# An expert loop in 64-row array halves, with the next pair's gate/up ahead of the down projection

## The chip, the core and the metric

The kernel runs on one core of one Trainium2 chip. The metric is the device time of one execution in microseconds (us). TensorE is called PE, VectorE DVE, ScalarE ACT, GpSimd POOL and SyncE SP, as the profile calls them.

## What is computed

Two gated layers over x of shape (4, 256, 256), all in float32. The first layer multiplies a cumulative attention with a feed-forward gate whose weights are looked up in a table of 16 values. The second layer multiplies a channel attention with a mixture of experts, and the change touches only the routed experts of that mixture:

```python
x = hidden_states.reshape(-1, D)                 # 1024 tokens, D = 256
scores = jax.nn.softmax(x @ gate_w.T, axis=-1)   # 64 experts
topk_w, topk_idx = jax.lax.top_k(scores, TOP_K)  # 6 of 64 for each token
...
buf = jnp.zeros((E, C, D), x.dtype).at[se, pos_c].add(...)   # C = 192 slots for each expert
g = jnp.einsum('ecd,efd->ecf', buf, w_gate)      # F = 176
u = jnp.einsum('ecd,efd->ecf', buf, w_up)
eo = jnp.einsum('ecf,edf->ecd', jax.nn.silu(g) * u, w_down)
gathered = eo[se, pos_c] * (sw * valid.astype(sw.dtype))[:, None]
y = jnp.zeros_like(x).at[st].add(gathered).reshape(B, S, D)
```

An expert that got at most 128 tokens is computed on 128 slots, one that got more on 192. Which experts those are depends on the data, so each engine reads it at run time and branches.

## The kernel before

Everything ahead of the experts (attention, the first feed-forward, the router, the shared expert) and the final sum stay as they are. The routed experts are the loop at `body` of each engine: 32 pairs of experts, four pairs (`UNROLL`) to a turn, seven turns by `Fori` and an eighth written out. In the code q is the first pair of a turn, u the place in it (0 to 3), e the expert of the pair.

For each pair the engines do this:

- SP loads the weights into `ring[u]` (`load_weights`, L418) and the tokens of both experts into `xe` (`load_slots`, L423), four pairs ahead. Weights of pair p + 4 are loaded once the down projection of pair p is done (`s_de`), since they take its place.
- PE (L940 to L976) runs gate and up of the pair, expert after expert: three outputs of each (112 columns of gate, 64 and 64 leftover columns of gate and up together, 112 columns of up), two contractions of 128 rows each. It then transposes the tokens of the next pair (`transpose_slots`, L856), and then runs down of the pair: for each block of slots a matmul over 112 rows of the hidden (`ha`, L971) and one over 128 rows (`hc`, L972), of which 64 rows belong to the other expert and are zero. A float32 matmul leaves two records in the trace, a transpose one.
- ACT takes one expert's transposed tokens out of PSUM (`take_slots`, L668), does the SiLU of the pair (`silus`, L715) and weighs the outputs with the router's weights (`weigh`, L726).
- DVE multiplies gate and up (`inners`, L1345), and then takes the next pair's slots (`take_slots`, L1304): it copies the other expert's transposed tokens out of PSUM, and writes for each slot its target row (`target`, L1319) and its weight (`weight`, L1321).
- POOL scatters each expert's weighed rows to HBM (`put`, L561, one indirect DMA for 128 rows and a second for the other 64), and confirms that the scatters have landed (`landed`, L577).

`target` and `weight` have four places, so pair p overwrites what the scatter of pair p - 4 reads. DVE therefore waits for `s_added` at L1316: it starts at 4, POOL adds one for each pair that it has confirmed, and the take of pair p waits until it is p + 1. POOL confirms in this order, which the change leaves as it is:

```python
for u in range(UNROLL):
    for e in range(2):
        put(e, q + u, u, late_of(u, last) is not None)
    if u >= 2 and not last:
        landed(q + (u - 2), u - 2, turn + 1)
if not last:
    for u in (UNROLL - 2, UNROLL - 1):
        landed(q + u, u, turn + 1)
```

`put` waits for ACT's weighing of its expert (`s_ya`), and the weighing for the down projection (`s_de`). The PSUM banks of gate/up (2 to 5) and of down (6 and 7) exist once: gate/up of a pair overwrites what the pair before left there.

Of the kernel before, what the change touches and what calls it, by code (L numbers as in the profile page):

```python
# [17 lines left out]
P = 128  # L18
# [5 lines left out]
ALU = mybir.AluOpType  # L24
# [6 lines left out]
DC = D // P  # L31
# [31 lines left out]
PAIRS = E // 2  # L63
UNROLL = 4
# [24 lines left out]
def program(nc, x_d, wqkv_d, wout_d, lut_d, guidx_d, didx_d, wq_d, wk_d, wv_d, wo_d,  # L89
            gate_d, wgu_d, wda_d, wdc_d, shg_d, shu_d, shd_d, out_d, stage=2):  # L90
    ctx = ExitStack()
    with ctx:
# [36 lines left out]
        xe = A[:, 4096:4096 + 4 * UNROLL * ROW].rearrange("p (b e j r) -> p b e j r", b=UNROLL, e=2, j=2)  # L129
        xeT = A[:, 8224:8224 + 1536].rearrange("p (b e c n) -> p b e c n", b=2, e=2, c=DC)  # L130
# [7 lines left out]
        hc = H[:, 4096:4096 + 768].rearrange("p (b e n) -> p b e n", b=2, e=2)  # L138
# [21 lines left out]
        ha = L[:, 0:768].rearrange("p (b e n) -> p b e n", b=2, e=2)  # L160
# [3 lines left out]
        rgu = [ring[:, u, 0:2 * DC * 2 * F].rearrange("p (e c m) -> p e c m", e=2, c=DC) for u in range(UNROLL)]  # L164
        rda = [ring[:, u, 1408:1920].rearrange("p (e d) -> p e d", e=2) for u in range(UNROLL)]
        rdc = [ring[:, u, 1920:2176] for u in range(UNROLL)]
# [105 lines left out]
        s_xz = sem("s_xz")  # L272
        s_hz = sem("s_hz")
# [6 lines left out]
        s_se = sem("s_se")  # L280
        s_he = sem("s_he")
# [96 lines left out]

        def linker(eng, s):

            n = [0]

            def link(ins):
                n[0] += 1
                ins.then_inc(s, 1)
                eng.wait_ge(s, n[0])
            return link

        @block.sync
        def _(sp):  # L390
# [27 lines left out]
            def load_weights(q, u):  # L418
                sp.dma_start(rgu[u], wgu_d[q]).then_inc(s_we[u], 16)
                sp.dma_start(rda[u][0:FA], wda_d[q]).then_inc(s_we[u], 16)  # L420
                sp.dma_start(rdc[u], wdc_d[q]).then_inc(s_we[u], 16)

            def load_slots(q, b, full):  # L423
                for e in range(2):
                    def load(first, rest):
                        sp.dma_start(xe[0:first, b, e, 0], slots_p[q, e, 0:first]).then_inc(s_xe[b], 16)
                        if rest:
                            sp.dma_start(xe[0:rest, b, e, 1], slots_p[q, e, P:CAP]).then_inc(s_xe[b], 16)
                        else:
                            sp.sem_inc(s_xe[b], 16)  # L430
# [175 lines left out]
        def _(act):  # L606
# [61 lines left out]
            def take_slots(b, n, full):  # L668
                def take(first, rest):
                    act.wait_ge(s_te, n)  # L670
                    act.copy(xeT[:, b, 0, :, 0:first + rest], slots_in(0, first + rest)).then_inc(s_te0, 1)

                by_size(act, full, take)
# [32 lines left out]
            take_slots(0, 1, full_of(act, 0)[0])  # L706

            def body(q, turn, last):
                full = full_of(act, q)
                for u in range(UNROLL):  # L710
                    b = u % 2
                    if u < UNROLL - 1 or not last:
                        next_full = full_of(act, q + (u + 1))
                    for e in range(2):
                        def silus(first, rest):  # L715
                            n = first + rest
                            act.wait_ge(s_gue, 2 * q + (2 * u + e + 1))

                            gates = ps[0:FA, 2 + 2 * e, 0:2 * CAP].rearrange("p (j n) -> p j n", j=2)
                            act.activation(sg[0:FA, b, e, :, 0:n], gates[:, :, 0:n], ACT.Silu).then_inc(s_se, 1)  # L720

                        by_size(act, full[e], silus)
                    if u < UNROLL - 1 or not last:
                        take_slots(1 - b, 2 * q + (2 * u + 3), next_full[0])
                    for e in range(2):
                        def weigh(first, rest):  # L726
                            act.wait_ge(s_de, 2 * q + (2 * u + e + 1))
# [8 lines left out]
                    full = next_full  # L736
# [9 lines left out]
        def _(pe):  # L746
# [109 lines left out]
            def transpose_slots(u, e, uses, full):  # L856

                def transpose(first, rest):
                    for j, m in ((0, first), (1, rest)):
                        if m:  # L860
                            for c in range(DC):
                                lo = (2 * c + j) * P
                                mm = pe.transpose(ps[:, e, lo:lo + P], xe[:, u, e, j, c * P:(c + 1) * P], ident[:])  # L863
                    mm.then_inc(s_te, 1)

                if e == 0:
                    pe.wait_ge(s_xe[u], 64 * uses)
                by_size(pe, full, transpose)
# [63 lines left out]
            pe.wait_ge(s_xz, 1)  # L932
            full = full_of(pe, 0)
            for e in range(2):
                transpose_slots(0, e, 1, full[e])
            pe.wait_ge(s_fa, sum(kind not in BY_DVE for kind, _ in JOBS))

            pe.wait_ge(s_hz, 1)

            def body(q, turn, last):  # L940
                full = full_of(pe, q)
                for u in range(UNROLL):
                    b = u % 2
                    pe.wait_ge(s_we[u], 48 * turn + 48)
                    for e in range(2):
                        def gate_up(first, rest):
                            n = first + rest
                            pe.wait_ge((s_te0, s_te1)[e], q + (u + 1))
                            for out, lo, m, s in ((ps[0:FA, 2 + 2 * e, 0:n], 0, FA, None),
                                                  (ps[:, 2 + 2 * e, CAP:CAP + n], 2 * FA, 2 * FC, s_gue),  # L950
# [470 lines left out]
```

## Time and profile before

| | us |
|---|---|
| time, median of 3 runs | 451.96 |
| lowest and highest of the 3 | 451.52, 455.26 |
| the profiled execution's own time | 452.47 |
| its span in the trace | 450.8 |
| mean granted clock of TensorE over the span | 0.974 of full |

The span is what the trace covers, from the first to the last instruction; the execution's own time is 1.7 us longer. Rows of the trace count their microseconds from the span's start. The expert loop runs from about 227 to about 417 us of it.

### The profile page before, as it was taken

The page shows a single profiled execution, that of the slowest core. Times are in us where ns is not written, and L with a number is a line of the kernel's source. Part 1 is how long each engine was busy: PE and PEld are TensorE (multiplying, and loading weights), DVE is VectorE, ACT ScalarE, POOL GpSimd, SP SyncE. Part 2 cuts the span into 40 slices and gives each one's busy share as a digit, 9 for nine tenths or more (in the row PEclk, how much of TensorE's full clock was granted, in tenths as well). Part 3 has the DMA queues.
Part 4 walks back from the last instruction along what each step waited for, and adds up shares of the span by engine and source line. Part 5 has one row for each costly group of instructions (what it writes and reads, how often), then busy time and mean ns, then how long its engine had stood idle before and what let it go on. Part 6 is the DMA issues. An engine that isn't in the chain of part 4 may idle for free.

```text
span 450.8 us, 9002 instructions
## 1 busy us (share of the span) xinstructions
PE 410.1 (91%) x2012; PEld 301.1 (67%) x2015; DVE 253.5 (56%) x674; ACT 153.8 (34%) x322; POOL 177.1 (39%) x184
## 2 busy tenths in 40 slices
PE   0999999899789898999699999999999999999684
PEld 0544444348674564468588898998888888897463
DVE  4999999999988979121023332433333313342356
ACT  1794021111147545112114343443344334343001
POOL 8980000038302187777304344342534342535100
PEclk9999999999899899899869999999999999999998
DMA  7999999981020022222337997999789957934993
GB/s 256 325 324 276 336 391 409 310 266 56 1 65 0 2 94 96 104 89 90 85 96 238 289 278 218 298 301 298 245 260 304 294 170 254 292 118 123 421 409 131
DMA packets 49662, 97.05 MB, mean 215 GB/s; under 512 B 6765, under 2 KB 24933, under 8 KB 49633
## 3 DMA queue, kind: packets, MB, share of 16 engines
q1 hardware_dynamic: 43632, 85.17, 59.1%
q0 software_dynamic: 5856, 11.54, 7.4%
q8 instruction: 12, 0.20, 0.2%
q14 instruction: 18, 0.14, 0.1%
q10 hardware_dynamic: 144, 0.01, 0.0%
HBM read 60.95 MB, written 39.93 MB: 224 GB/s over the span
## 4 chain that ended last, share of the span: by engine, by line
PE 46%; DVE 21%; POOL 10%; issue 8%; DMA 8%; ACT 3%; POOLq 2%; SPq 1%; ACTq 0%; DVEq 0%
PE ps L953 18%; POOL slots L554 9%; PE ps L971 7%; PE ps L972 6%; PE ps L766 5%; DMA R<-parts 4%; PE ps L778 3%; PE ps L863 3%; DVE A L1154 3%; DVE ring L1077 2%; DMA parts<-H,target 2%; DVE ring L1072 2%; DVE H L1031 1%; DVE W L1077 1%; DVE A L1121 1%
## 5 line engine op out<-in xcount | busy, mean ns | idle before, releaser
L569 POOL DMA_INDIRECT parts<-H,target x73 | 70.4, 964 | 120.0 <-ACT H L731 63.6
L953 PE MATMUL ps<-A,ring 128*112 128x128 f32 (+3 forms) x768 | 103.3, 292 | 1.1 <-issue 1.1
L953 PEld LDWEIGHTS ps<-A,ring 128*112 128x112 f32 (+1 forms) x768 | 98.4, 185 | 8.2 <-issue 7.1
L1348 DVE TENSOR_TENSOR H<-ps,L 64x128 f32<-64x128 f32 (+1 forms) x64 | 19.8, 309 | 114.6 <-ACT L L720 111.9
L554 POOL DMA_INDIRECT slots<-R,addr_u x48 | 48.9, 1018 | 30.5 <-issue 30.5
L731 ACT ACTIVATE H<-ps,weight 128x256 f32<-128x256 f32 (+1 forms) x79 | 35.7, 471 | 55.0 <-PE ps L972 54.2
L971 PE MATMUL ps<-ring,L 112*128 112x256 f32 (+1 forms) x158 | 48.5, 388 | 0.4 <-DVE L L1351 0.4
L972 PE MATMUL ps<-ring,H 128*128 128x256 f32 (+1 forms) x158 | 47.1, 379 | 0.0
L720 ACT ACTIVATE L<-ps 112x256 f32<-112x256 f32 (+1 forms) x64 | 26.1, 409 | 52.2 <-PE ps L953 49.6
L790 PE MATMUL ps<-xT,W 128*128 128x512 f32 (+1 forms) x88 | 39.0, 596 | 2.9 <-DVE H L1031 1.6
L538 POOL TENSOR_TENSOR A<-A 128x512 f32<-128x512 f32 x4 | 10.8, 2699 | 65.9 <-DVE A L1121 65.9
L790 PEld LDWEIGHTS ps<-xT,W 128*128 128x128 f32 (+1 forms) x88 | 16.1, 187 | 25.4 <-issue 23.7
L972 PEld LDWEIGHTS ps<-ring,H 128*128 128x128 f32 (+1 forms) x158 | 28.4, 180 | 5.9
L971 PEld LDWEIGHTS ps<-ring,L 112*128 112x128 f32 (+1 forms) x158 | 24.2, 179 | 9.1 <-issue 6.5
L863 PE MATMUL ps<-ident,A 128*128 128x128 f32 x158 | 23.2, 278 | 4.3 <-DMA A<-slots 4.3
L904 PE MATMUL ps<-xT,W 128*128 128x512 f32 (+1 forms) x48 | 22.7, 634 | 2.4 <-DVE H L1294 2.4
L1310 DVE COPY A<-ps 128x256 f32<-128x256 f32 (+1 forms) x32 | 14.9, 467 | 17.1 <-PE ps L863 16.1
L532 POOL TENSOR_SCALAR R<-ident_b,lut_p 128x128 bf16<-128x128 bf16 x18 | 23.9, 1343 | 0.2 <-POOL lut_p L525 0.2
L863 PEld LDWEIGHTS ps<-ident,A 128*128 128x128 f32 x158 | 19.1, 144 | 5.0 <-issue 4.7
L811 PE MATMUL ps<-W,H 128*128 128x256 f32 (+1 forms) x96 | 21.1, 379 | 0.6 <-DVE H L1031 0.6
L766 PE MATMUL ps<-xT,H 128*128 128x512 f32 x48 | 21.0, 596 | 0.0
L811 PEld LDWEIGHTS ps<-W,H 128*128 128x128 f32 (+1 forms) x96 | 18.1, 190 | 3.9 <-issue 1.4
(168 smaller groups left out, 581.5 us busy)
## 6 DMA issues: line engine op xcount, KB each, us to landing
ring<-in_wgu SPq DMA_DIRECT2D x32, 704.0 KB, 4.8
slots<-zeros SPq DMA_DIRECT2D x1, 12384.0 KB, 51.4
A<-slots SPq DMA_DIRECT2D x64, 129.0 KB, 3.3
ring<-in_wda SPq DMA_DIRECT2D x32, 224.0 KB, 4.9
parts<-zeros SPq DMA_DIRECT2D x1, 6144.0 KB, 65.1
R<-parts SPq DMA_DIRECT2D x8, 768.0 KB, 11.8
late<-zeros SPq DMA_DIRECT2D x1, 4096.0 KB, 37.2
ring<-in_wdc SPq DMA_DIRECT2D x32, 128.0 KB, 5.2
```

The costliest lines, as they stand in the source:

```text
L532: ins = pool.tensor_scalar(diag[:, k, i], ident_b[:], lut_p[:, i, k:k + 1], None, ALU.mult)
L554: pool.indirect_dma_start(out=slots, out_offset=bass.IndirectOffsetOnAxis(ap=addr_u[:, n:n + 1], axis=0), in_=rows[:, t, k], in_offset=Non ...
L569: pool.indirect_dma_start(out=out, in_=ye[0:m, u, e, j], out_offset=bass.IndirectOffsetOnAxis(ap=target[0:m, u, e, j:j + 1], axis=0), in_o ...
L720: act.activation(sg[0:FA, b, e, :, 0:n], gates[:, :, 0:n], ACT.Silu).then_inc(s_se, 1)
L731: ins = act.activation(ye[0:m, u, e, j], ps[0:m, 6 + e, j * D:(j + 1) * D], ACT.Copy, scale=weight[0:m, u, e, j:j + 1])
L766: mm = pe.matmul(ps[:, 4 + i % 4], wqkv[:, c, m * P:(m + 1) * P], xT[:, c, half[hf]], start=c == 0, stop=c == DC - 1)
L790: mm = pe.matmul(ps[0:last - first, 2 * (j % 2) + bank], wgu0[:, c, lo + first:lo + last], xT[:, c, half[hf]], start=c == 0, stop=c == DC - 1)
L811: mm = pe.matmul(ps[:, 4 + t // 2, t % 2 * D:(t % 2 + 1) * D], h0[0:m, f, t * P:(t + 1) * P], wd0[0:m, f], start=f == 0, stop=f == FT - 1)
L863: mm = pe.transpose(ps[:, e, lo:lo + P], xe[:, u, e, j, c * P:(c + 1) * P], ident[:])
L953: mm = pe.matmul(out, rgu[u][:, e, c, lo:lo + m], xeT[:, b, e, c, 0:n], start=c == 0, stop=c == DC - 1)
L971: pe.matmul(out, ha[0:FA, b, e, slot], rda[u][0:FA, e], start=True, stop=False)
L972: mm = pe.matmul(out, hc[:, b, e, slot], rdc[u], start=False, stop=True)
```

## The change

- *Array halves.* Expert 0 of a pair lives in rows 0 to 63 of the array and of SBUF, expert 1 in rows 64 to 127. All contractions are cut into pieces of at most 64 rows (gate/up: four of 64; down: 64, 48 and 64), and instructions of the two experts alternate. `ha` and `hc` become `hid`, and the zero rows go. Transposes are of 64 slots each, both experts in turn.
- *Order on PE.* An iteration u is now: transposes of pair u + 2, gate/up of pair u + 1, down of pair u. Ahead of gate/up PE waits for DVE's leftover products of the pair before (`s_hc`, new), ahead of its up part for the others (`s_he`).
- *Order on ACT and DVE.* Both follow PE: they take the slots of pair u + 2, then do the SiLU and the products of pair u + 1; ACT then weighs pair u. DVE's wait for `s_added` moves with the take. Weighing waits until both experts' downs are done.
- *Small parts.* Per pair DVE does six products instead of four, two copies of 64 rows instead of one of 128, and `target` and `weight` in blocks of 64 rows; ACT copies in two pieces. SP loads the weights in two DMAs (704 and 384 KB) instead of three, and 64 partitions of two slots each instead of 128 partitions.

```diff
+HP = P // 2
+KC = D // HP
+BLOCKS = CAP // HP
+H_ROWS = ((0, HP), (HP, FA - HP), (FA, FC))
...
             def load_weights(q, u):
-                sp.dma_start(rgu[u], wgu_d[q]).then_inc(s_we[u], 16)
-                sp.dma_start(rda[u][0:FA], wda_d[q]).then_inc(s_we[u], 16)
-                sp.dma_start(rdc[u], wdc_d[q]).then_inc(s_we[u], 16)
+                sp.dma_start(rgu[u], wgu_d[q].rearrange("p (c m) -> p c m", c=KC)).then_inc(s_we[u], 16)
+                sp.dma_start(rd[u], wde_d[q].rearrange("p (k d) -> p k d", k=len(H_ROWS))).then_inc(s_we[u], 16)
...
+            def gate_up(u, b, uses, pair, before, full):
+
+                pe.wait_ge(s_we[u], uses)
+                pe.wait_ge(s_te0, pair + 1)
+                pe.wait_ge(s_te1, pair + 1)
+                if before is not None:
+                    pe.wait_ge(s_hc, before)
+
+                def step(sizes_of):
+                    for bank, at, lo, m, s in ((2, 0, 0, FA, None), (2, CAP, 2 * FA, 2 * FC, s_gue), (3, 0, FA, FA, s_ue)):
+                        if s is s_ue and before is not None:
+                            pe.wait_ge(s_he, before)
+                        for c in range(KC):
+                            for e in range(2):
+                                n = sum(sizes_of[e])
+                                mm = pe.matmul(ps[0:m, bank + 2 * e, at:at + n], rgu[u][own(e), c, lo:lo + m],
+                                               xeT[own(e), b, c // 2, c % 2, 0:n], start=c == 0, stop=c == KC - 1)
...
+            def down(u, b, pair, full):
+
+                pe.wait_ge(s_ya, 2 * pair + 2)
+                pe.wait_ge(s_he, pair + 1)
...
             def body(q, turn, last):
-                full = full_of(pe, q)
+                full, next_full = full_of(pe, q), full_of(pe, q + 1)
                 for u in range(UNROLL):
...
+                    if u < UNROLL - 2 or not last:
+                        after_full = full_of(pe, q + (u + 2))
+                        transpose_slots((u + 2) % UNROLL, turn + ((u + 2) // UNROLL + 1), q + (u + 2), after_full)
                     if u < UNROLL - 1 or not last:
...
+                        gate_up((u + 1) % UNROLL, (u + 1) % 2, 32 * turn + 32 * ((u + 1) // UNROLL + 1), q + (u + 1), q + (u + 1), next_full)
+                    down(u, u % 2, q + u, full)
+                    full, next_full = next_full, after_full
...
+            def inners(b, pair, full):
+
+                def step(sizes_of):
+                    for e in range(2):
+                        n = sum(sizes_of[e])
+                        dve.wait_ge(s_se, 2 * pair + (e + 1))
+                        ins = dve.tensor_tensor(hid[own(e), b, 2, 0:n], ps[FC:2 * FC, 2 + 2 * e, CAP:CAP + n],
+                                                sg[0:FC, b, e, 1, 0:n], ALU.mult)
+                    ins.then_inc(s_hc, 1)
...
             def body(q, turn, last):
...
+                    if u < UNROLL - 2 or not last:
+                        after_full = full_of(dve, q + (u + 2))
+                        take_slots((u + 2) % UNROLL, turn + ((u + 2) // UNROLL + 1), 2 * q + (2 * u + 6), q + (u + 3),
+                                   after_full, late_of(u + 2, last))
                     if u < UNROLL - 1 or not last:
-                        next_full = full_of(dve, q + (u + 1))
...
-                    if u < UNROLL - 1 or not last:
-                        take_slots((u + 1) % UNROLL, turn + ((u + 1) // UNROLL + 1), 2 * q + (2 * u + 4), q + (u + 2),
-                                   next_full, late_of(u + 1, last))
-                    full = next_full
+                        inners((u + 1) % 2, q + (u + 1), next_full)
+                    full, next_full = next_full, after_full
```

The order in which the instructions stand, with the semaphores that each waits for. First DVE before, in the loop's first iteration: the last product of a pair, behind it the take of the next pair (A is `xe`, H and L hold the hidden, the branch is the one for 192 slots).

```order
L1347 ISA
L1348 TENSOR_TENSOR H<-ps,L 64x128 [waits s_se]
L1351 TENSOR_TENSOR L<-ps,L 112x128 [waits s_ue]
L376 UNCONDITIONAL_BRANCH
L374 REGISTER_ALU
L374 COMPARE_AND_BRANCH
L1309 ISA
L1310 COPY A<-ps 128x384 [waits s_te]
L1314 ISA
L1316 REGISTER_ALU [waits s_xe1]
L1319 TENSOR_SCALAR target<-A 128x1 [waits s_added]
L1321 COPY weight<-A 128x1
```

The operation that waits for `s_added` is the take of pair 1 there, behind both products of pair 0. DVE now, the same iteration: first the take of pair 2, with its wait,

```order
L1338 ISA
L1340 COPY A<-ps 64x2x128 [waits s_te]
L1340 COPY A<-ps 64x2x128
L1343 ISA
L1345 REGISTER_ALU [waits s_xe2]
L1350 TENSOR_SCALAR target<-A 64x1 [waits s_added]
L1351 COPY weight<-A 64x1
L1350 TENSOR_SCALAR target<-A 64x1
L1351 COPY weight<-A 64x1
L377 UNCONDITIONAL_BRANCH
```

and, behind the same operations for the other expert, the products of pair 1:

```order
L1350 TENSOR_SCALAR target<-A 64x1
L1351 COPY weight<-A 64x1
L1350 TENSOR_SCALAR target<-A 64x1
L1351 COPY weight<-A 64x1
L377 UNCONDITIONAL_BRANCH
L375 COMPARE_AND_BRANCH
L375 REGISTER_ALU
L375 COMPARE_AND_BRANCH
L1368 ISA
L1369 TENSOR_TENSOR H<-ps,L 64x192 [waits s_se]
L1368 REGISTER_ALU
L1369 TENSOR_TENSOR H<-ps,L 64x192 [waits s_se]
```

So the wait for `s_added` has moved from behind a pair's products to ahead of them, and from the next pair to the one after. PE before, at the end of the first iteration: the last down of pair 0, then gate/up of pair 1, which waits for weights and tokens alone.

```order
L967 ISA
L971 MATMUL ps<-ring,L 128x256 [waits s_he]
L972 MATMUL ps<-ring,H 128x256
L376 UNCONDITIONAL_BRANCH
L374 COMPARE_AND_BRANCH [waits s_we1]
L948 REGISTER_ALU
L953 MATMUL ps<-A,ring 112x192 [waits s_te0]
```

PE now, in the second iteration: the transposes of pair 3, then gate/up of pair 2.

```order
L884 MATMUL ps<-ident,A 128x64 x8
L377 UNCONDITIONAL_BRANCH
L375 COMPARE_AND_BRANCH [waits s_te1,s_hc,s_te0,s_we2]
L375 REGISTER_ALU
L375 COMPARE_AND_BRANCH
L967 MATMUL ps<-A,ring 112x192 x8
L967 MATMUL ps<-A,ring 128x192 x8
L967 MATMUL ps<-A,ring 112x192 [waits s_he]
L967 MATMUL ps<-A,ring 112x192 x7
```

Gate/up now waits for `s_hc`, DVE's products of pair 1, on the branch ahead of it. And the end of gate/up and the down behind it, in the first iteration (short experts):

```order
L967 MATMUL ps<-A,ring 112x128 x8
L967 MATMUL ps<-A,ring 128x128 x8
L967 MATMUL ps<-A,ring 112x128 [waits s_he]
L967 MATMUL ps<-A,ring 112x128 x7
L377 UNCONDITIONAL_BRANCH
L976 ISA
L375 COMPARE_AND_BRANCH [waits s_he,s_ya]
```

Down of pair 0 stands behind gate/up of pair 1, where it stood ahead of it.

## Rows read from the trace of the kernel before

**Rows 1.** The page's first part: busy time, share and instructions by engine

```profile
PE 410.1 (91%) x2012; PEld 301.1 (67%) x2015; DVE 253.5 (56%) x674; ACT 153.8 (34%) x322; POOL 177.1 (39%) x184
```

**Rows 2.** Windows: PE, PEld, DVE, ACT, POOL busy us; PEclk, DMA share, GB/s

```profile
300.00:320.00 20.00, 20.00 (x139) 18.37 (x138) 8.20 (x36) 7.98 (x19) 8.30 (x9) 1.00 0.94 289
```

**Rows 3.** PE's timeline: start us, us, operation, count; pairs 12 and 13

```profile
301.25 0.60 PE L863 MATMUL ps<-ident,A 128*128 128x128 f32 x4
301.68 0.60 PE L971 MATMUL ps<-ring,L 112*128 112x256 f32 x2
...
303.42 2.80 PE L953 MATMUL ps<-A,ring 128*112 128x128 f32 x24
306.06 0.82 PE L863 MATMUL ps<-ident,A 128*128 128x128 f32 x6
```

**Rows 4.** PE's timeline, a pair with one long expert (pair 14)

```profile
308.45 3.43 PE L953 MATMUL ps<-A,ring 128*112 128x128 f32 x24
311.72 0.82 PE L863 MATMUL ps<-ident,A 128*128 128x128 f32 x6
```

**Rows 5.** PE's timeline, a pair with two long experts (pair 30)

```profile
403.19 4.06 PE L953 MATMUL ps<-A,ring 128*112 128x192 f32 x24
407.09 0.60 PE L863 MATMUL ps<-ident,A 128*128 128x128 f32 x4
```

**Rows 6.** Groups of DVE by line and form, 226 to 422 us

```profile
L1348 DVE TENSOR_TENSOR H<-ps,L 64x128 f32<-64x128 f32 x49 | 14.4, 294 | 89.4 <-ACT L L720 86.7 <-issue 2.4
...
L1348 DVE TENSOR_TENSOR H<-ps,L 64x192 f32<-64x192 f32 x15 | 5.4, 360 | 25.2 <-ACT L L720 25.2
```

**Rows 7.** Waits, 226 to 422 us: us in total, times, longest

```profile
DVE target L1319 <- POOLq L590: 5.2, 10, 1.2
```

**Rows 8.** DMA issues: count, KB each, median us to landing

```profile
ring<-in_wgu SPq DMA_DIRECT2D x32, 704.0 KB, 4.8
```

**Rows 9.** Timeline of all engines around the end of pair 2

```profile
247.65 0.47 ACT L731 ACTIVATE H<-ps,weight 128x256 f32<-128x256 f32 x1 [0.80 <-PE ps L972]
247.80 0.60 PE L972 MATMUL ps<-ring,H 128*128 128x256 f32 x2
...
248.51 0.47 ACT L731 ACTIVATE H<-ps,weight 128x256 f32<-128x256 f32 x1 [0.39 <-PE ps L972]
...
248.97 0.98 POOL L569 DMA_INDIRECT parts<-H,target  x1 [1.58 <-ACT H L731]
...
250.45 0.97 POOL L569 DMA_INDIRECT parts<-H,target  x1 [0.50 <-issue]
...
252.31 0.15 DVE L1319 TENSOR_SCALAR target<-A 128x1 uint32<-128x1 f32 x1 [0.15 <-POOLq L590]
...
252.62 0.14 DVE L1321 COPY weight<-A 64x1 f32<-64x1 f32 x1
```

**Rows 10.** PE's timeline where the loop starts, after an idle stretch

```profile
224.85 1.54 PE L863 MATMUL ps<-ident,A 128*128 128x128 f32 x6 [4.33 <-DMA A<-slots]
227.06 6.31 PE L953 MATMUL ps<-A,ring 128*112 128x128 f32 x24 [0.67 <-issue]
```

**Rows 11.** POOL's timeline: the second scatter of a long expert

```profile
239.87 0.92 POOL L569 DMA_INDIRECT parts<-H,target  x1 [0.30 <-issue]
```

**Rows 12.** Windows around that start, columns as in rows 2

```profile
222.00:224.00 2.00, 0.00 (x0) 0.00 (x0) 0.00 (x0) 0.00 (x0) 0.00 (x0) 0.64 0.67 162
...
230.00:232.00 2.00, 2.00 (x8) 1.96 (x8) 0.28 (x1) 0.00 (x0) 0.00 (x0) 0.50 0.32 78
...
234.00:236.00 2.00, 2.00 (x11) 1.42 (x10) 0.95 (x7) 0.47 (x1) 0.00 (x0) 1.00 0.19 55
```

**Rows 13.** PE's timeline: 16 equal matmuls, twice

```profile
116.78 5.37 PE L821 MATMUL ps<-wout,A 128*128 128x256 f32 x16 [2.90 <-DVE A L1155]
...
132.26 3.72 PE L821 MATMUL ps<-wout,A 128*128 128x256 f32 x16 [0.83 <-DVE A L1155]
```

**Rows 14.** PE's timeline: the router's logits

```profile
129.46 1.97 PE L802 MATMUL ps<-gatew,xT 128*128 128x64 f32 x16 [1.21 <-ACT xT L654]
```

More of the change, by code:

```diff
@@ L670, in take, with silus, silu @@
                     act.wait_ge(s_te, n)
-                    act.copy(xeT[:, b, 0, :, 0:first + rest], slots_in(0, first + rest)).then_inc(s_te0, 1)
-                by_size(act, full, take)
+                    for h in range(2):
+                        ins = act.copy(xeT[own(0), b, :, h, 0:first + rest], slots_in(0, first + rest)[own(h)])
+                    ins.then_inc(s_te0, 1)
+                by_size(act, full[0], take)
+            def silus(b, n, full):
+                for e in range(2):
+                    def silu(first, rest):
+                        size = first + rest
+                        act.wait_ge(s_gue, n + e)
+                        gates = ps[0:FA, 2 + 2 * e, 0:2 * CAP].rearrange("p (j n) -> p j n", j=2)
+                        act.activation(sg[0:FA, b, e, :, 0:size], gates[:, :, 0:size], ACT.Silu).then_inc(s_se, 1)
+                    by_size(act, full[e], silu)
             for j, (kind, n) in enumerate(JOBS):
@@ L855, in _, with transpose_slots, transpose @@
             pe.wait_ge(s_w1a, 16 * 5)
[L856 to L868, printed above, removed]
+            def transpose_slots(u, uses, pair, full):
+                pe.wait_ge(s_xe[u], 64 * uses)
+                if pair is not None:
+                    pe.wait_ge(s_te0, pair)
+                    pe.wait_ge(s_te1, pair)
+                def transpose(sizes_of):
+                    for j in range(BLOCKS):
+                        for c in range(DC):
+                            for e in range(2):
+                                if j * HP < sum(sizes_of[e]):
+                                    lo = 2 * c * P + j * HP
+                                    mm = pe.transpose(ps[:, e, lo:lo + HP], xe[own(e), u, j, c * P:(c + 1) * P],
+                                                      ident[own(e), own(e)])
+                    mm.then_inc(s_te, 2)
+                by_sizes(pe, full, transpose)
             for j, (kind, n) in enumerate(JOBS):
@@ L1317, in take @@
                         present = [(j, m) for j, m in ((0, first), (1, rest)) if m]
[L1318 to L1321 removed]
+                        for j in range(BLOCKS):
+                            if j * HP < first + rest:
+                                to, at = own(j % 2), slice(j // 2, j // 2 + 1)
+                                far = dve.tensor_scalar(target[to, u, e, at], xe[own(e), u, j, D:D + 1], FAR, None, ALU.add)
+                                ins = dve.tensor_copy(weight[to, u, e, at], xe[own(e), u, j, D + 1:D + 2])
                         if region is not None:
```

159 lines of the change are left out of this document (69 added, 90 removed).

## The prediction

> **What bounds the kernel now.** I read the page's busy row first, then windows over the expert loop, then TensorE's timeline, the waits, and the timeline of all engines around one wait. TensorE (PE) is busy 91% of the span [rows 1] and without a gap for whole stretches of the loop, at full clock, beside DMA engines that are 0.94 busy [rows 2]. So a pair costs what its matmuls cost. Two short experts (128 slots): gate and up from 303.42 to 306.06, 2.64 us for 24 records; four transposes, 301.25 to 301.68, 0.43; eight down records, 301.68 to 303.42, 1.74 [rows 3]. Together 4.81. With one long expert (192 slots) gate/up takes 308.45 to 311.72, 3.27 [rows 4]; with two, 403.19 to 407.09, 3.90 [rows 5]. VectorE's products ran 49 times on 128 slots and 15 times on 192 [rows 6]; the timeline shows two pairs whose 24 gate/up records are all of the long kind, so 11 pairs have one long expert, 2 have two, 19 none.
>
> One wait matters though it costs nothing today: VectorE waits ten times, 5.2 us in all, 1.2 at most, for POOL's s_added before it may overwrite `target` [rows 7]. PE never feels it, because VectorE has the rest of the iteration as slack.
>
> **The change, part by part.**
> *Tiles.* I assume first that the halves of the array run beside each other, which no row of before shows. Then a short pair's gate/up is 24 steps of two, each as long as a record now: 2.64 again, no gain. Its eight transposes are four steps: 0.43. Its downs are three pieces times two passes, 6 steps for 8 records: 1.74 x 6/8 = 1.31, a gain of 0.43. A pair with one long expert runs gate/up at the longer one's pace, 3.90 for 3.27, a loss of 0.63; its downs are 12 steps for 12 records. Two long ones: 12 down steps for 16, gain 4 x 0.22 = 0.87, and 0.2 in transposes. Sum: 19 x -0.43 + 11 x 0.63 - 2 x 1.1 = -8.2 + 6.9 - 2.2 = -3.5 us, I take -4. Other ends: if the halves queue for their weight loads, +66 (a rival below).
>
> *VectorE, ScalarE, loads.* VectorE gets two products, a copy and four small operations more per pair, about 0.9 us at their present spacing, ScalarE one copy. They lie beside PE's 4.4 us: VectorE is busy 8.2 of 20 now [rows 2]. Without that cover it would be at most 32 x 0.9 = 29. Weights come in two DMAs instead of three, 1088 KB for 1056; they land about 5 us after issue [rows 8], and gate/up now wants them one iteration earlier, two iterations after issue, some 9 us. Cost 0; should that fail, DMA at 0.94 busy is the pace, no worse than now.
>
> *The order, which decides.* VectorE's program used to multiply pair p, then take the slots of p+1. Now its iteration p takes p+2, then multiplies p+1. The take still waits for s_added >= its pair + 1, that is, until POOL has confirmed the scatter of the pair four before. POOL's program is unchanged: in a turn of four it confirms the first pair behind the scatter of the third, and the second behind that of the fourth. So the take of pair 8, in iteration 6, waits for pair 4's confirmation, which stands behind the scatter of pair 6, which needs ScalarE's weighing of 6, which needs down(6): the end of that same iteration. Queued behind the waiting instruction on VectorE are the products of pair 7, and gate/up of pair 8 now waits for them (s_hc) ahead of down(7). PE can run only the transposes meanwhile. The take of pair 9 does the same one iteration later. Pairs 4, 5, 8, 9, ... 28, 29: 14 stalls. The pairs between wait for confirmations that stand right behind these, with time to spare.
>
> The length of one, from the first turn, where POOL has no backlog [rows 9]: pair 2's last down record starts at about 248.02 (the second of the two from 247.80), call it T. Its second weighing starts at 248.51, T + 0.5. POOL's two scatters start at 248.97 and 250.45, and VectorE goes on at 252.31, T + 4.3. There the first weighing was at 247.65, before T, because the two experts' downs followed each other. Now both end together, so the first weighs at T + 0.5, 0.87 later, and POOL with it: T + 5.2. Eight small operations at 0.06 (252.31 to 252.62 for six) and a branch: + 0.6. Two products of 0.29 [rows 6]: + 0.6. PE's start after its release, by the 0.67 before gate/up at 227.06 [rows 10]: + 0.5. So gate/up starts at T + 6.9; unhindered it would start behind the transposes, at T + 0.7. A stall is 6.2 us, 14 are 87. Each long expert of a scattered pair adds a scatter of 0.92 + 0.30 [rows 11] to the chain: 8 of them, + 10. Bounds: with the wait of VectorE as now, T + 4.3, and half the start-up, 14 x 4.5 = 63; with twice the confirmation's lag, 14 x 7.5 = 105.
>
> *The clock.* After 4.33 us without matmuls the granted clock stood at 0.50 at 230 to 232, and was back at 1.00 from 234 [rows 10, 12]; the gate/up that ran through it took 6.31 us, against 3.43 for the same 24 records later [rows 4, 10]. That is 2.9 lost. After 2.90 idle, 16 matmuls took 5.37 us for 3.72 [rows 13], 1.65 lost. A stall of 6 us should cost something like it, the middle of the two, 2.3 each: + 32; bounds 0 and 14 x 2.9 = 41.
>
> Sum: 452.5 (the profiled execution's own time, 0.5 above the median of the runs, so it serves as that) - 4 + 87 + 10 + 32 = 577.5. I predict 578 us.
>
> **Rivals.**
> *The halves queue for weight loads, about 648.* The 16 logit records stream only 64 columns, yet took 1.97 us, some 0.11 each [rows 14]: there the load of 128 columns sets the pace, not the stream. Gate/up now issues 48 loads where it had 24. If they pass one at a time, at 0.105 since two thirds have 112 columns, gate/up takes 48 x 0.105 = 5.0: with the downs' gains a short pair loses 5.0 - 2.64 - 0.43 = 1.9, a mixed one 1.7, a long one 0.2. 19 x 1.9 + 11 x 1.7 + 0.4 = 55, and 0.3 a pair for transposes, 10: about +66 instead of -4. Against it: the two halves read different rows of SBUF, so nothing in the data joins them.
> The Trainium skill (TensorEngine Tiling (Array Packing), Key Properties) says that tiles work independently and may load weights and multiply in parallel. By that rule the load queue is not there and the sum is the 578 above; no run here shows it yet.
>
> *The wait stays hidden, 449, not slower.* If POOL's confirmations come before VectorE needs them, nothing but the tiles counts: 452.5 - 4 = 449, and hardly less, because at 0.94 busy the DMA engines would set the pace of a pair at about 4.7 us. For it: the wait costs PE nothing now. Against it: before, VectorE already arrives early by up to 1.2 us [rows 7], and the change brings it one whole iteration forward, in front of an event that by program order cannot come before down of that iteration. It decides only if the chain from T were shorter than the transposes, 0.5 us; the trace has 4.3.
>
> *Short stalls at full clock, about 505.* If POOL overlaps its two scatters' confirmations better than in the first turn and PE keeps its clock: 452.5 - 4 + 14 x 4.0 = 505. For it: POOL's idle time between scatters is partly issue, not transfer. Against: both clock rows.
>
> **How the numbers follow.** Forecast 0.62 (its own range 520 to 605: 452.5 - 4 + 10 with 63 and 0, or with 105 and 41), queued loads 0.22, short stalls 0.09, hidden wait 0.07. The range 500 to 660 takes in the first, most of the second and of the third. A measurement of this kernel tells about 1% from no change. Only the hidden wait can land within 1% or below: faster 0.02, same 0.05, slower 0.93.
>
> **What would show it.** In the profile after: PE idle some 6 us before gate/up of the pairs 4, 5, 8, 9 and so on, released by VectorE's 64-row products; VectorE's `target` operation idle 4 to 5 us behind POOL at the same pairs; ScalarE and POOL busy while PE is not; granted clock well below 1 in slices of the loop; two unstalled iterations in each turn at some 4.4 to 7.4 us. If those iterations take 7 us and more for short pairs, the loads queue. If PE waits nowhere in the loop, my reading of the order is wrong; if it waits but at full clock, only the third term is.

## The result, and the profile after

The changed kernel takes 693.9 us (median of 4 runs, 693.0 to 697.6) where the kernel before, beside it, takes 453.4 (451.5 to 455.3): ratio 1.533, 95% interval 1.527 to 1.539. The prediction was 578, with a range of 500 to 660. It is slower, as predicted, but by 241 us and not by 126.

The page's busy row and clock row of the changed kernel (busy us, share of the span, instructions; then the granted clock in tenths over 40 slices):

```profile
span 693.0 us, 11468 instructions
...
PE 471.9 (68%) x3066; PEld 350.8 (51%) x3069; DVE 304.5 (44%) x895; ACT 160.3 (23%) x354; POOL 179.1 (26%) x184
...
PEclk9999999899998688678658786778678667878789
```

TensorE was busy 91% of the span [rows 1]; now no engine is above 68%, and from the slice where the expert loop begins the clock stands at 5 to 8 tenths. So the loop waits. The waits of the changed kernel in the loop, 220 to 670 us (total, times, longest):

```profile
DVE target L1350 <- POOLq L599: 196.8, 14, 18.8
...
PEld ps L967 <- issue: 118.6, 34, 11.0
PE ps L967 <- issue: 94.5, 30, 10.8
...
PE ps L884 <- issue: 43.7, 13, 7.2
...
PE ps L967 <- DVE H L1369: 18.3, 4, 7.5
```

The first row answers to [rows 7]: ten waits of 5.2 us in all became 14 of 196.8, and 14 is the number that the prediction counted. But the rows that end TensorE's idle time read otherwise than predicted. Gate/up (L967) waits four times for VectorE's products, 18.3 us; thirty times, 94.5 us, it is put down to "issue", which means that the profile shows nothing that it waited for. One stall in the timeline of the changed kernel shows how the two follow each other:

```profile
377.63 1.57 PE L986 MATMUL ps<-ring,H 64*128 64x256 f32 x12 [0.96 <-issue]
379.33 0.84 ACT L746 ACTIVATE H<-ps,weight 128x256 f32<-128x256 f32 x2 [3.63 <-PE ps L986]
...
380.66 0.97 POOL L578 DMA_INDIRECT parts<-H,target  x1 [7.72 <-ACT H L746]
...
382.12 0.97 POOL L578 DMA_INDIRECT parts<-H,target  x1 [0.50 <-issue]
...
383.73 0.15 DVE L1350 TENSOR_SCALAR target<-A 64x1 uint32<-64x1 f32 x1 [13.32 <-POOLq L599]
...
384.66 0.60 DVE L1369 TENSOR_TENSOR H<-ps,L 64x128 f32<-64x128 f32 x2
...
389.47 2.91 PE L967 MATMUL ps<-A,ring 64*112 64x128 f32 x24 [9.65 <-issue]
```

The chain from the end of the downs is the predicted one, link by link: weighing, two scatters, VectorE's target, its products, which have ended at 385.3. There TensorE was to start after 0.5 us. It starts at 389.47. Two more views say what it did meanwhile: the branches at the size tests, 260 to 390 us of before and after (PEldq and DVEq are the sequencers of TensorE and VectorE; ns min/median/max), and the instruction queue in the same stretch of after (packets, MB), in which before has no such row at all:

```profile
L374 PEldq COMPARE_BRANCH  x163: 65/202/210, 261.4 to 389.7; - x163
```

```profile
L375 PEldq COMPARE_BRANCH  x62: 70/215/4192, 259.9 to 386.0; - x62
```

```profile
q8 instruction: 27, 0.44, 1.6%
q14 instruction: 13, 0.11, 0.2%
```

In this stretch a branch of TensorE that took 0.21 us at most now takes up to 4.19, and instructions are fetched all through the loop. Over the whole execution q8 went from 12 packets to 98, q14 from 18 to 49. What the halves themselves do was as assumed: 48 gate/up records of a pair take 2.90 us at full clock (below, in e5), where 24 of the whole array took 2.80 [rows 3]; one behind the other at that pace they would take 5.6, by this estimate.

**Theories.** W: the 14 waits for GpSimd are the cost, and are longer than predicted. F: TensorE's loop, with four variants of every step, is too long to stay where the engine executes it from, and every turn fetches it again. C: the halved clock comes first and stretches everything.

### The profile page after: what moved, and what is told of

It is laid out like the page before. It is cut to its first block, busy times and chain, and to the rows that moved or that the text cites. A ratio compares the mean times of both kernels' runs of the same rounds, so it can differ in the third digit from the quotient of the medians.

```text
span 693.0 us, 11468 instructions
## 1 busy us (share of the span) xinstructions
PE 471.9 (68%) x3066; PEld 350.8 (51%) x3069; DVE 304.5 (44%) x895; ACT 160.3 (23%) x354; POOL 179.1 (26%) x184
## 3 DMA queue, kind: packets, MB, share of 16 engines
q8 instruction: 98, 1.61, 1.0%
## 4 chain that ended last, share of the span: by engine, by line
PE 41%; issue 23%; DVE 17%; POOL 7%; DMA 4%; POOLq 3%; ACT 3%; SPq 1%; DVEq 1%; ACTq 0%
PE ps L967 22%; PE ps L986 11%; POOL slots L563 6%; PE ps L781 3%; POOLq L371 2%; PE ps L793 2%; DVE A L1185 2%; PE ps L884 2%; DVE ring L1108 1%; DMA ring<-late 1%; ACT H L746 1%; DVE ring L1103 1%; DVE H L1062 1%; PE ps L836 1%; DVE target L1350 1%
## 5 line engine op out<-in xcount | busy, mean ns | idle before, releaser
L967 PE MATMUL ps<-A,ring 64*112 64x128 f32 (+3 forms) x1536 | 158.2, 375 | 112.8 <-issue 94.5
L967 PEld LDWEIGHTS ps<-A,ring 64*112 64x112 f32 (+1 forms) x1536 | 148.8, 253 | 118.6 <-issue 118.6
L1350 DVE TENSOR_SCALAR target<-A 64x1 uint32<-64x1 f32 x143 | 21.2, 148 | 199.8 <-POOLq L599 196.8
L986 PE MATMUL ps<-ring,H 64*128 64x256 f32 (+3 forms) x474 | 81.6, 432 | 21.2 <-issue 18.9
L986 PEld LDWEIGHTS ps<-ring,H 64*128 64x128 f32 (+3 forms) x474 | 52.7, 203 | 39.5 <-issue 30.9
L1340 DVE COPY A<-ps 64x256 f32<-64x256 f32 (+1 forms) x64 | 30.0, 469 | 79.4 <-PE ps L884 50.9
L884 PE MATMUL ps<-ident,A 64*128 64x64 f32 x286 | 21.4, 267 | 57.5 <-issue 43.7
L884 PEld LDWEIGHTS ps<-ident,A 64*128 64x128 f32 x286 | 17.4, 168 | 68.2 <-issue 67.7
L1376 DVE TENSOR_TENSOR H<-ps,L 64x128 f32<-64x128 f32 (+3 forms) x128 | 38.9, 304 | 13.1 <-PE ps L967 10.9
L681 ACT COPY A<-ps 64x256 f32<-64x256 f32 (+1 forms) x64 | 24.3, 380 | 62.3 <-PE ps L884 55.7
L541 POOL TENSOR_SCALAR R<-ident_b,lut_p 128x128 bf16<-128x128 bf16 x18 | 25.7, 1445 | 0.2 <-POOL lut_p L534 0.2
```

The source lines that it names most:

```text
L541: ins = pool.tensor_scalar(diag[:, k, i], ident_b[:], lut_p[:, i, k:k + 1], None, ALU.mult)
L884: mm = pe.transpose(ps[:, e, lo:lo + HP], xe[own(e), u, j, c * P:(c + 1) * P], ident[own(e), own(e)])
L967: mm = pe.matmul(ps[0:m, bank + 2 * e, at:at + n], rgu[u][own(e), c, lo:lo + m], xeT[own(e), b, c // 2, c % 2, 0:n], start=c == 0, stop=c ...
L986: mm = pe.matmul(ps[0:m, 6 + e, j * D:(j + 1) * D], hid[at, b, k, j * P:j * P + m], rd[u][at, k], start=k == 0, stop=k == len(H_ROWS) - 1)
L1340: ins = dve.tensor_copy(xeT[own(1), b, :, h, 0:first + rest], slots_in(1, first + rest)[own(h)])
L1350: far = dve.tensor_scalar(target[to, u, e, at], xe[own(e), u, j, D:D + 1], FAR, None, ALU.add)
```

## The experiments

"Instructions" are those in one turn's code (four pairs) of an engine, counted in the program; an fp32 matmul counts four (two weight loads, two products, as the records have it), a transpose two. q8 and q14 are packets of the whole execution.

| kernel | PE instr. | DVE instr. | q8 | q14 | us (median) | to before, 95% |
|---|---|---|---|---|---|---|
| before | 815 | 204 | 12 | 18 | 452.5 | |
| after | 2,580 | 333 | 98 | 49 | 693.9 | 1.527 to 1.539 |
| e1_wait_later | 2,580 | 346 | 98 | 49 | 633.2 | 1.377 to 1.412 |
| e2_small_code | 1,146 | 333 | 15 | 49 | 586.4 | 1.280 to 1.302 |
| e3_both | 1,146 | 346 | 15 | 49 | 486.8, 502.8 | |
| e5_both_dve | 1,146 | 197 | 15 | 17 | 472.1 | 1.037 to 1.047 |
| e11_waits_only | 1,146 | 197 | 15 | 18 | 584.5 | 1.283 to 1.302 |
| e9_meta_first | 1,146 | 197 | 15 | 17 | 476.4 | 1.048 to 1.060 |
| e12_landed_first | 1,146 | 197 | 15 | 17 | 489.1 | 1.071 to 1.085 |
| e4_dead_code | 2,591 | 204 | 98 | 17 | 607.7 | 1.318 to 1.359 |
| e8_dead_42 | 2,175 | 204 | 89 | 17 | 574.2 | 1.259 to 1.274 |
| e7_dead_30 | 1,791 | 204 | 74 | 17 | 554.6 | 1.216 to 1.230 |
| e6_dead_dve | 815 | 332 | 12 | 19 | 453.0 | 0.997 to 1.003 |
| e10_dead_dve_60 | 815 | 452 | 12 | 50 | 474.3 | 1.041 to 1.056 |

### The wait alone, the code alone, both

e1_wait_later splits VectorE's take: the copies stay early, `target` and `weight` with their wait go back behind the products (`meta`). ScalarE's weighing then waits for them (`s_meta`) where it waited for `s_added`. Both parts are in e3, e5 and e9 as well.

```diff
-                        take_slots((u + 2) % UNROLL, ..., q + (u + 3), after_full, late_of(u + 2, last))
+                        take_slots((u + 2) % UNROLL, 2 * q + (2 * u + 6), after_full)
                     if u < UNROLL - 1 or not last:
                         inners((u + 1) % 2, q + (u + 1), next_full)
+                        meta((u + 1) % UNROLL, ..., q + (u + 2), next_full, late_of(u + 1, last))
```

> The changed kernel, with one part undone: VectorE's take of the second next pair (copies alone) stays ahead of the products, and the targets and weights, with their wait for GpSimd's landed scatter, stand behind the products again. Theory W (the 14 waits for GpSimd are what costs; the prediction's own sum): they go, and with them the clock's loss, to 694 - 14 x 6.2 - 10 - 32 = about 565 us. Theory F (TensorE's instructions no longer stay in its memory, because the loop holds four variants of every step, and it waits for them at branches): the waits were mostly beside waits for instructions; 640 to 690 us, with TensorE's idle time ended by issue as before and some 98 packets of instructions on q8. Theory C (the half clock is the cause, and the waits follow it): granted clock under 0.85 and over 600 us whatever is undone while the halves stay.

633.2 us. The 14 waits are gone and 61 us with them; 181 are left, with 98 packets as before and TensorE's branches of up to 4.66 us. W alone falls: it wanted 565. F had 640 to 690, so the waits cost somewhat more beside the fetches than it allowed. C stands so far: the granted clock is 0.85.

e2_small_code leaves VectorE alone and shortens TensorE's program: in transposes and downs a long expert's third block is issued first under an If of its own, and gate/up has two variants, both experts at 128 slots, or both at 192 if either is long (`full[2]`). The columns of a short expert that are then computed beside a long one hold zeros at first; it is time that the longer half takes anyway. In the diff gate/up stands first, the downs second.

```diff
-                by_sizes(pe, full, step)
+                with pe.If(full[2]):
+                    step(((P, REST), (P, REST)))
+                with pe.Else():
+                    step(((P, 0), (P, 0)))
...
-                by_sizes(pe, full, step)
+                for e in range(2):
+                    with pe.If(full[e]):
+                        step(1, REST, (e,))
+                step(0, P, (0, 1)).then_inc(s_de, 2)
```

> The changed kernel, with TensorE's code alone made shorter: transposes and down steps issue a long expert's extra block under an If of its own and the rest once, gate/up has two variants (both experts at 128 slots, or both at 192) in place of four; by my count some 264 instructions of a pair in place of 608 (168 before). VectorE's waits stay where the change put them. Theory F: the waits at branches go; what is left is the prediction's sum, about 578 us, with q8's instruction packets well under 98. Theory W: nothing moves, 685 to 700 us. Theory C: over 600 us, the clock as low as after the change.

586.4 us, 108 less, with the same 3,066 matmul records and VectorE's 14 waits still there (144.5 us in all). q8 fell from 98 packets to 15.

> Both edits of the two kernels beside it: short code on TensorE and VectorE's wait for the landed scatter behind the products. Theories W and F together: what is left is the 64-row tiles, about 449 us by the prediction's first term, and the granted clock in the loop returns to about 1.00. If F alone were the cause it would equal the kernel with short code; if W alone, the kernel with the later wait. Theory C: over 600 us.

486.8 us in one run and 502.8 in the other, of which the trace is. Neither cause alone gives it, so both are at work. Theory C falls here: the halves are all still there, and the clock of this kernel is 0.94 of full speed, against 0.82 after the change. But 449 it is not. Its waits name VectorE, and q14 still has 49 packets:

```profile
DVE A L1348 <- issue: 54.6, 23, 9.2
```

### The length of TensorE's program alone

e4_dead_code is the kernel before, with code that is never executed. (The declared bound of the table entry is raised so that the branch stays in the program.)

```diff
-            both = eng.value_load(kinds[...], min_val=0, max_val=3)
+            both = eng.value_load(kinds[...], min_val=0, max_val=7)
...
+            def never(cond, u, b):
+                with pe.If(cond):
+                    for _ in range(55):
+                        pe.matmul(ps[0:FA, 2, 0:P], rgu[u][:, 0, 0, 0:FA], xeT[:, b, 0, 0, 0:P], ...)
```

`cond` is `both > 3`, and the entry is never above 3. The block stands behind gate/up and behind down of every pair; e7 and e8 have 30 and 42 in place of 55.

> The kernel before (128-row tiles, its own order and waits), with 110 matmuls of a pair added on TensorE under a condition that never holds: the same work is executed, but the loop's code is some 608 instructions of a pair, as long as the changed kernel's. Theory F: instructions are fetched again in every turn; at the changed kernel's 4.2 us a packet of 16 KB and some 10 packets a turn, 8 turns take 40 us and more each in place of 28, so 530 to 600 us, with q8's packets near 98 in place of 12. Theory W: 452 us, nothing waits for GpSimd more than before. Theory C: the clock falls only if waits come first; alone it says 452 us.

607.7 us, a little above F's 530 to 600: 155 us for instructions that nobody executes. Its waits in the loop (220 to 600 us), and its branches from 260 to 390 us:

```profile
PEld ps L958 <- issue: 81.6, 25, 12.5
PE ps L958 <- issue: 70.3, 17, 12.1
```

```profile
L374 PEldq COMPARE_BRANCH  x80: 70/211/3652, 260.0 to 389.7; - x80
```

These are the rows of the changed kernel in a kernel that has neither its tiles nor its order. VectorE's wait for GpSimd, which W lives on, is 0.5 us in two times. F is shown.

> The kernel before, with 60 matmuls of a pair under a condition that never holds on TensorE: 1,791 instructions in the loop's code by my count (815 without, 2,591 with the 110 of the earlier run). If the loop must fit into a memory of its own, and this still fits: 452 us and q8 near 12 packets. If the cost grows with length from the start: about 530 us.

> The same with 84 matmuls of a pair under the condition: 2,175 instructions in the loop's code. Theory of a memory that the loop no longer fits into: nearly all of the cost of the longest loop is there at once, 560 to 600 us, q8 80 packets or more. If the cost grows in proportion to length: about 570 us, with the shorter one half way.

554.6 and 574.2 us. Neither reading of the shorter loop, 452 or 530, fitted: 1,791 instructions are already fetched again in every turn (74 packets), while 1,146 are not (15, in e2). Between 1,791 and 2,591 the time grows with length. Beyond the 12 packets of before, the three kernels have 62, 77 and 86 more and cost 102, 122 and 155 us more: 1.6 to 1.8 us a packet of 16.4 KB (1.61 MB by 98). That includes what the clock loses by the waits: granted 0.87 to 0.93 over these runs, where before has 0.97. e8 by itself fits both of its readings, 560 to 600 and 570; it is e7 and e4 on either side that show the growth.

### VectorE's program

e5_both_dve shortens VectorE's loop as well: targets and weights are always written for three blocks of both experts, and the products have two variants in place of four.

```diff
-                    by_size(dve, full[e], write)
+                    write()
...
-                by_sizes(dve, full, step)
+                with dve.If(full[2]):
+                    step(((P, REST), (P, REST)))
+                with dve.Else():
+                    step(((P, 0), (P, 0)))
```

> The kernel with both edits, and VectorE's loop made shorter too: targets and weights are written for all three 64-slot blocks of both experts with no branch, products in two variants in place of four; some 197 instructions in the loop's code (before 204, after the change 333, with the later wait 346). Theory F for VectorE as well: q14's packets fall from 49 to about 18, the 55 us that VectorE's take waited for issue go, and what is left is the 64-row tiles alone: 445 to 456 us, clock near 1.00. If the take waited for something else that the profile puts down to issue: 487 to 503 us as without this edit.

472.1 us, 15 less than e3's 486.8. q14 is at 17 packets, and VectorE's take waits 23.6 us for issue in place of 54.6; the longest of those waits fell from 9.2 to 2.3. So VectorE's instructions were part of it, but 445 to 456 was not reached.

> The kernel before, with 30 copies of a pair added on VectorE under a condition that never holds: the same work, but the loop's code on VectorE is 332 instructions, as long as the changed kernel's 333, in place of 204. Theory F for VectorE: q14's packets rise from 18 to about 49 and the time to 470 to 500 us, as the 40 us between the kernel with both edits and 452. If VectorE's instructions don't matter: 452 us.

> The kernel before, with 60 copies of a pair in place of 30 under the condition that never holds on VectorE: 452 instructions in its loop's code. If VectorE's loop too must fit into a memory of its own, the edge lies near 340 instructions (332 did not fetch, 333 and 346 in the other kernels did): q14's packets 60 or more and 465 to 500 us. If q14's 49 packets of the changed kernel have another cause: 452 us and some 20 packets.

With 332 instructions the kernel before stays at 453.0 us and 19 packets, where 470 to 500 was expected. With 452 it takes 474.3, and 50 packets where 60 or more were expected: 22 us for VectorE's copies that are never executed. Its products (L1348) wait 23.3 us for issue, in three times, where before has 2.4 in one. VectorE's loop has an edge too. The changed kernel's 333 instructions lay beyond it and 332 here did not, so the count alone doesn't place it; whether the position of the code in memory does was not tried.

### The waits alone: the world that the prediction worked out

e11_waits_only has short code on both engines and the wait where the change put it: e5 without e1's edit.

> The changed kernel with short code on both engines, and VectorE's wait for the landed scatter ahead of the products, where the change put it: the world that the prediction worked out, with no engine waiting for its instructions. Its sum says 578 us: 14 waits of 6.2 us, 10 us of second scatters, 32 us of clock over 449. By the measured kernels: 586 less VectorE's instructions (495 less 472), some 563 us. If the waits cost little by themselves (and only with late instructions): under 500 us.

584.5 us. This run prices the prediction's terms one by one, because ahead of gate/up TensorE now waits for nothing but VectorE. TensorE's groups in the loop, of this kernel and then of e5 (busy, mean ns, then idle time before and what ended it):

```profile
L970 PE MATMUL ps<-A,ring 64*112 64x128 f32 (+3 forms) x1536 | 140.5, 350 | 91.5 <-DVE H L1376 91.4
L989 PE MATMUL ps<-ring,H 64*128 64x256 f32 (+3 forms) x474 | 68.8, 385 | 2.2 <-ACT H L747 2.2
L883 PE MATMUL ps<-ident,A 64*128 64x64 f32 x286 | 17.3, 235 | 18.6 <-DMA A<-slots 9.4 <-issue 9.0
```

```profile
L970 PE MATMUL ps<-A,ring 64*112 64x128 f32 (+3 forms) x1536 | 112.5, 300 | 0.9
L989 PE MATMUL ps<-ring,H 64*128 64x256 f32 (+3 forms) x474 | 69.4, 389 | 2.9 <-ACT H L747 2.2 <-issue 0.7
L883 PE MATMUL ps<-ident,A 64*128 64x64 f32 x286 | 17.3, 236 | 21.9 <-DMA A<-slots 11.2 <-issue 10.5
```

The stalls cost 91.4 us in 14 waits, 6.5 each, at pairs 4, 5, 8, 9 and so on to 29. The same 1,536 gate/up records take 28.0 us more, at a granted clock that is 0.69 in a stretch such as 300 to 320 us. Together 119; the two medians differ by 112. One stall in the timeline of this kernel:

```profile
270.81 0.97 POOL L579 DMA_INDIRECT parts<-H,target  x1 [12.44 <-ACT H L747]
272.62 0.97 POOL L579 DMA_INDIRECT parts<-H,target  x1 [0.84 <-issue]
...
274.50 0.15 DVE L1359 TENSOR_SCALAR target<-A 64x1 uint32<-64x1 f32 x1 [11.28 <-POOLq L600]
...
276.81 4.50 PE L970 MATMUL ps<-A,ring 64*112 64x128 f32 x48 [5.38 <-DVE H L1376]
```

The downs ended at 269.35; VectorE goes on 5.15 us later, and gate/up starts at half clock (granted 0.50 from 274 to 280 us), 4.50 us for 48 records of two short experts.

### What is left, and two tries to take it back

TensorE's groups in the loop of before:

```profile
L953 PE MATMUL ps<-A,ring 128*112 128x128 f32 (+3 forms) x768 | 103.3, 292 | 1.1 <-issue 1.1
L971 PE MATMUL ps<-ring,L 112*128 112x256 f32 (+1 forms) x158 | 48.5, 388 | 0.4 <-DVE L L1351 0.4
L972 PE MATMUL ps<-ring,H 128*128 128x256 f32 (+1 forms) x158 | 47.1, 379 | 0.0
L863 PE MATMUL ps<-ident,A 128*128 128x128 f32 x158 | 23.2, 278 | 4.3 <-DMA A<-slots 4.3
```

Idle time ahead of the three steps: 5.8 us before, 25.7 in e5. The difference, 19.9, is the 19.6 by which e5 is slower, and nearly all of it stands ahead of the transposes: 11.2 for loads of slots, 10.5 for issue. Busy time over the whole execution is the same, 410.5 us against 410.1 [rows 1]. So the tiles together neither cost nor gain: the busy times differ by 0.4 us, though the mean clock of e5 is a little lower (0.966 against 0.974). In an undisturbed stretch of e5's timeline of TensorE, a short pair takes 4.71 us from its gate/up to the next (300.41 to 305.12), nearly the 4.81 of before:

```profile
300.41 2.90 PE L970 MATMUL ps<-A,ring 64*112 64x128 f32 x48
303.14 1.47 PE L989 MATMUL ps<-ring,H 64*128 64x256 f32 x12
304.53 0.46 PE L883 MATMUL ps<-ident,A 64*128 64x64 f32 x8
305.12 2.90 PE L970 MATMUL ps<-A,ring 64*112 64x128 f32 x48
```

e9_meta_first moves e5's `meta(u + 1)` ahead of `inners(u + 1)`, so that buffers come free sooner:

> The kernel with both edits and short code on both engines, with VectorE's targets and weights of the next pair ahead of that pair's products in place of behind them. In the run without this, SyncE's loads of slots came late twice behind the targets (5.97 and 6.87 us on the chain that ended last). If that is what holds it above the kernel before: 455 to 463 us. If the rest is the loop's turns or the products: 470 us as without it. If GpSimd's landed scatter is late for the earlier place: above 475 us.

476.4 us, no gain. At the earlier place GpSimd's confirmation is late again (in e5 this row has 4.5 us in five waits):

```profile
DVE target L1365 <- POOLq L600: 31.4, 11, 4.6
```

e12_landed_first is e11 with one move in GpSimd's program:

```diff
+                    if u >= 2 and not last:
+                        landed(q + (u - 2), u - 2, turn + 1)
                     for e in range(2):
                         put(e, q + u, u, late_of(u, last) is not None)
-                    if u >= 2 and not last:
-                        landed(q + (u - 2), u - 2, turn + 1)
```

> The kernel with short code on both engines and VectorE's wait where the change put it, with one thing moved on GpSimd: at the third and fourth pair of a turn, the confirmation that the scatters of two pairs earlier have landed stands ahead of this pair's scatters, no longer behind them. VectorE's wait is the same, what it waits for comes one down step earlier. If the 14 stalls come from the confirmation's place behind scatters that need the down held up behind VectorE, they go: 445 to 475 us, granted clock 0.96 or more, the wait of targets for GpSimd under 40 us in place of 146. If VectorE waits for the scatters' landing itself, about 584 us as without the move. Below 451 us it would beat the kernel before.

489.1 us, outside the band that was expected, but 95 less than e11 for two lines moved. So the stalls did come from where the confirmation stands. VectorE still waits, more often and shorter, and little of it reaches TensorE:

```profile
DVE target L1359 <- POOLq L600: 52.6, 21, 5.1
...
PE ps L970 <- DVE H L1376: 11.7, 9, 3.7
```

No version here beats the kernel before. Why e5's slots and issue waits ahead of the transposes are longer than before's was not settled.

## Why the prediction was wrong

**The stalls: right in place, number and size.** 14 waits, at the pairs named, released as the chain said. Predicted 87 us and 10 for second scatters; e11 shows 91.4 for both. By the sum VectorE goes on 5.2 us after the last down record starts, in the stall above 5.15 after the downs end. Gate/up follows 7.5 us after their end, where the sum had 6.9; e11 writes four more small operations in between. The sum's lower bound doesn't follow from its own terms: with VectorE's wait as before and half the start-up a stall is 6.2 - 0.9 - 0.25, some 5.1 us, not 4.5.

**The clock: right in kind and size for those stalls.** 32 us predicted, 28.0 in e11. In the changed kernel it is more, because the loop waits more: gate/up 158.2 us busy, downs 81.6, transposes 21.4, which is 62 above e5. That e11's 584.5 lies so near 578 is luck in part: the stalls and the clock came out 10 us lower than their 129, and TensorE's idle time ahead of the transposes, 18.6 us where before has 4.3, had no term.

**The tiles: the first assumption right, the gain not there.** The halves do run beside each other; -4 us was predicted, and e5 shows no difference in busy time. In the short pair above, the downs' step is 1.39 us from start to start, near the sum's 1.31, but gate/up is 2.73 for its 2.64 and the transposes 0.59 for its 0.43, and a gain of 0.43 a pair became 0.10. The rival of queued weight loads falls with it: it wanted 5.0 us for a gate/up that takes 2.90. The Trainium skill (TensorEngine Tiling (Array Packing), Key Properties) says that tiles work independently and may load weights and multiply in parallel; the trace agrees, with those 48 records and their loads in 2.90 us.

**The step that failed: the sum had no term for the program's length.** The prediction weighed VectorE's and ScalarE's added operations by what they take when executed, and had nothing for TensorE's four variants of every step, of which only one runs: it put them at zero without a reason. No bound of its range took in such a cost. e4 shows it alone: 155 us at the changed kernel's length, in a kernel that is otherwise the one before; e10 shows VectorE's share, 22 us at a longer loop than the changed kernel has. In the changed kernel itself, taking TensorE's variants away (e2) gives back 108 us. Since e11, the world without fetches, is at 584.5, what the fetches add to the predicted world is 109 us, and 578 + 109 is 687, against 693.9 measured. The parts do not add up one by one (155, 22 and 112 for the waits, on e5's 472, would give 761): where TensorE waits for a fetch, VectorE's wait for GpSimd can run beside it. In the stall shown above they follow each other; how often each was so was not counted.

The Trainium skill (Runtime: NRT & Kernel Launch, Instruction fetch mechanics) says that an engine executes from a small memory that is refilled in blocks of 256 instructions, and that a taken branch to a target outside the current two blocks waits for a fetch. The trace agrees on the wait: branches of up to 4.19 us where 0.21 was the longest in the same stretch of before. It does not agree on two blocks: by my count a loop of 1,146 instructions, more than four blocks, was not fetched again. The section gives 2048 instructions for TensorE's memory; a loop of 1,791 was already fetched anew in each turn, so here the edge lies between 1,146 and 1,791, and the measurement decides.

**The rivals.** The hidden wait and the short stalls fell, as the prediction's own reasons against them had it. None of the four cases held the second cause.

## What to carry to other kernels

Code under a branch that is not taken is not free in a loop: count the instructions of a loop's whole body, all variants, on each engine, and look in the page's queue rows whether the instruction packets grow and in the trace whether branches get long. Prefer one common step with a short optional piece ahead of it to a variant for every combination; here that turned 98 packets into 15 and gave 108 us.

Before moving a wait forward, write down behind which instruction of the other engine the event stands that ends it. Where it stands behind work that needs what is queued after the wait, it is a stall at every turn, and its length can be read off the trace of before; moving the event in the other engine's program may be the smaller edit, as the two lines of e12 were.

## What the runs showed of the hardware that was not expected

- A loop of TensorE with 1,791 instructions or more was fetched again in every turn; one with 1,146 was fetched once. Each further packet of 16.4 KB cost 1.6 to 1.8 us of the kernel's time.
- VectorE has an edge as well: a loop of 332 instructions was not fetched again in one kernel, one of 452 was, and one of 333 in another was. 32 further packets of 8.2 KB (0.40 MB by 49) cost 22 us, 0.7 each.
- The time of a fetch shows in no wait that has a name: TensorE's rows say "issue", and only a branch's own duration and the instruction queues give it away.
- Two 64-row halves load weights and multiply beside each other: 48 records in 2.90 us, where 24 of the whole array took 2.80 [rows 3].
